# The front of a language-model tower in another order, and products two tiles wide

**Profiler page.** How to read it: one execution, slowest core, us unless ns; L and a number is a source line. 1 busy time by engine, 2 the same in 40 slices (tenths; PEclk the granted TensorE clock), 3 DMA queues, 4 the chain that set the end, 5 groups by cost and what they waited for, 6 DMA issues and landing times.

```text
span 898.3 us, 15318 instructions
## 1 busy us (share of the span) xinstructions
PE 732.9 (82%) x4818; PEld 623.5 (69%) x4819; DVE 555.7 (62%) x924; ACT 561.8 (63%) x847; POOL 520.4 (58%) x434
## 2 busy tenths in 40 slices
PE   0787977058978998899889997359999999999993
PEld 0333332047867897789778986359999999999992
DVE  2838784369979897989798995923333333333331
ACT  0257756579989998999899991034444444444430
POOL 4414265549999999999999993012333333333331
PEclk9997988579999999999999999679999999999997
DMA  6010000011111112431253150747222222222224
GB/s 131 22 27 1 2 2 1 0 47 49 60 38 57 48 49 84 147 100 49 82 148 100 58 166 1 188 118 211 35 37 39 39 37 35 35 35 35 35 29 112
DMA packets 45869, 55.87 MB, mean 62 GB/s; under 512 B 15408, under 2 KB 33328, under 8 KB 45664
## 3 DMA queue, kind: packets, MB, share of 16 engines
q1 hardware_dynamic: 37568, 42.97, 15.7%
q0 software_dynamic: 8256, 12.33, 8.3%
HBM read 45.71 MB, written 11.67 MB: 64 GB/s over the span
## 4 chain that ended last, share of the span: by engine, by line
PE 56%; ACT 18%; DVE 10%; POOL 6%; issue 5%; DMA 1%; SPq 1%; POOLq 0%; DVEq 0%; ACTq 0%
PE bank L1182 41%; ACT arena L679 7%; PE bank L1266 7%; ACT arena L685 7%; PE bank L1278 5%; DVE hT L944 2%; DVE arena L875 2%; POOL arena L465 1%; PE bank L1440 1%; DVE h_own L944 1%; POOL rstdg L452 1%; SPq L325 1%; DMA router_sb<-in_router 1%; DVE hact L865 1%; PE bank L1257 1%
## 5 line engine op out<-in xcount | busy, mean ns | idle before, releaser
L679 ACT ACTIVATE arena<-arena 128x512 f32<-128x512 f32 x256 | 181.4, 711 | 22.6 <-PE bank L1266 20.5
L685 ACT ACTIVATE arena<-arena 128x508 f32<-128x508 f32 x256 | 180.2, 706 | 11.1 <-DVE arena L925 11.1
L1266 PE MATMUL bank<-ident,arena 128*128 128x128 f32 x1024 | 159.9, 280 | 26.0 <-ACT arena L679 12.9
L549 POOL DMA_INDIRECT sums<-yt,to_u x39 | 61.9, 1587 | 174.5 <-DVE from_u L1134 86.2
L944 DVE TENSOR_TENSOR_SCAN hT<-arena,bank 128x512 f32<-128x512 f32 x128 | 152.5, 1207 | 16.4 <-PE bank L1266 8.3
L1266 PEld LDWEIGHTS bank<-ident,arena 128*128 128x128 f32 x1024 | 120.5, 144 | 50.8 <-ACT arena L679 25.4
L1182 PEld LDWEIGHTS bank<-xT,arena 128*128 128x128 f32 x1248 | 148.2, 195 | 7.2 <-ACT arena L765 3.4
L1182 PE MATMUL bank<-xT,arena 128*128 128x128 f32 x1248 | 148.7, 278 | 4.7 <-ACT xT L760 4.7
L1141 DVE TENSOR_TENSOR bank<-bank,b1T 128x512 f32<-128x512 f32 x78 | 54.6, 700 | 83.7 <-PE bank L1182 83.7
L765 ACT ACTIVATE arena<-arena 128x2048 f32 x39 | 74.5, 1910 | 37.4 <-SPq L409 29.8
L1153 DVE TENSOR_TENSOR yt<-bank,h_res 128x256 f32<-128x256 f32 x39 | 16.6, 425 | 107.4 <-PE bank L1182 107.4
(11 more groups left out here) (195 smaller groups left out, 1279.0 us busy)
## 6 DMA issues: line engine op xcount, KB each, us to landing
c_bc<-c_rows SPq DMA_DIRECT2D x64, 256.0 KB, 3.2
arena<-in_w SPq DMA_DIRECT2D x16, 1024.0 KB, 6.7
expert_in<-hact SPq DMA_DIRECT2D x4, 512.0 KB, 4.4
sums<-h_res SPq DMA_DIRECT2D x4, 512.0 KB, 5.2
arena<-in_w_in SPq DMA_DIRECT2D x1, 1024.0 KB, 5.3
h_res<-in_b SPq DMA_DIRECT2D x1, 1024.0 KB, 9.2
xt<-expert_in,from_u POOLq DMA_INDIRECT x39, 2.8
sums<-yt,to_u POOLq DMA_INDIRECT x39, 3.8
```

The costliest lines, as they stand in the source:

```text
L549: nc.gpsimd.indirect_dma_start(out=sum_dram, out_offset=bass.IndirectOffsetOnAxis(ap=to_u[k][:, :], axis=0), in_=yt[:, k, :], in_offset=No ...
L679: nc.scalar.activation(wT[:, q % WSL, j, :], dtuT[:, g % 2, j, :], ACT.Copy, scale=bT[:, j, q:q + 1]).then_inc(s["wT_ready"], 1)
L685: nc.scalar.activation(seqs(decay[u % ASL])[:, :, 1:L], seqs(dt_sb[:, g, d, :])[:, :, 1:L], ACT.Exp, scale=a_sb[:, d, n:n + 1]).then_inc(s ...
L1266: ins = nc.tensor.transpose(dbt_ps[u % DSL][:, bass.ts(j, P)], wT[:, q % WSL, j, bass.ts(d, P)], ident[:, :])
```

**Starting point.**

| | us |
|---|---|
| median of 3 runs (900.52 to 904.08) | 902.91 |
| the profiled execution, its own time | 900.15 |
| its span | 898.3 |
| busy PE / PEld | 732.9 / 623.5 |
| busy DVE / ACT / POOL | 555.7 / 561.8 / 520.4 |
| granted TensorE clock, mean | 0.935 |
| chain that ended last: PE / ACT / DVE / POOL | 56% / 18% / 10% / 6% |

**Reference program.**

```python
h = embedding[token_ids]                       # 16 sequences of 128 tokens, 256 wide
x = layernorm(h)                               # (x - mean) / sqrt(var + 1e-5)
xn = layernorm(x) * ln_w + ln_b                # a norm of the normed rows
xc, z = split(xn @ W_in.T)                     # 2 x 512 wide
xconv = silu(causal_conv4(xc) + conv_b)
dt, B, C = split(xconv @ W_xproj.T)            # 16, 16, 16
dt = softplus(dt @ W_dt.T + b_dt)
s_t = exp(dt * A) * s_(t-1) + dt * B * xconv   # 16 states for each of 512 channels
y = (sum_n s * C + xconv * Dskip) * silu(z)
h = h + x + y @ W_out.T
h = h + mixture_of_experts(layernorm(h))       # 8 experts, 2 for each token, 256 -> 1024 -> 256, gelu
```

**Modification.** In the front there is one set of statistics for each row: with its variance v, both norms come from it, the second as (x - mean) * (v(1 + eps) + eps^2)^-0.5, and h + x as a product of the second norm and a factor. The mask of the rows moves from DVE to ACT. The first five loads have a semaphore of their own. The loops over groups are unrolled and the order on each engine is new. The softplus works on 128 x 2048 at once, with the correction on DVE and the additions on POOL. The first input tiles of the scan are made beside the last group's step sizes. In the scan stage POOL multiplies two tiles in one instruction, with six buffers each. The sum is the output tensor itself, so the last copy is gone; empty slots of an expert's last tile now add their zero to real rows, whose indices a new chain of small operations works out.

```diff
-    HSL = 4
-    GSL = 5
+    HSL = 6
+    GSL = 6
-    Y_LAG = 3
+    Y_LAG = 4
-    sum_dram = nc.dram_tensor("sums", [NTOK + P, C], F32).ap()
+    sum_dram = out.rearrange("s t c -> (s t) c")
...
             sp.wait_ge(s["yt_added"], 16 * TILES)
-            sp.dma_start(out.rearrange("s t c -> (s t) c"), sum_dram[0:NTOK, :]).then_inc(s["out_stored"], 16)
-            sp.wait_ge(s["out_stored"], 16)
...
-            with pool.Fori(0, NG - 2) as g:
-                chain.enter(g, 3 * ND // 2)
-                inputs(g + 2)
-                steps(g)
-                chain.leave(NG - 2)
-            steps(NG - 2)
-            steps(NG - 1)
+            roots(0)
+            gather(2)
+            roots(1)
+            gather(3)
+            roots(2)
+            roots(3)
+            for g in range(NG - 1):
+                add_up(g, range(ND))
+            add_up(NG - 1, range(LAST_ADDS))
...
-                nc.gpsimd.tensor_tensor(g_buf[u % GSL], h_buf[u % HSL], c_bc[:, q % CSL, :],
-                                        ALU.mult).then_inc(s["g_ready"], 1)
+                nc.gpsimd.tensor_tensor(g_pair[u // 2 % 3], h_pair[u // 2 % 3], bc(c_bc[:, q % CSL, :], 1, 2, GW),
+                                        ALU.mult).then_inc(s["g_ready"], 2)
...
+            def step_log(g):
+                chain.settle()
+                nc.scalar.activation(sp_e, sp_e, ACT.Exp, scale=-1.0).then_inc(s["exp_ready"], 1)
+                act.wait_ge(s["exp_ready"], g + 1)
+                if g > 0:
+                    act.wait_ge(s["dt_ready"], g * ND)
+                nc.scalar.activation(sp_l, sp_e, ACT.Ln, bias=1.0).then_inc(s["ln_ready"], 1)
...
+            statistics_in(0)
+            norms_in(0)
+            residual_in(0)
+            statistics_in(1)
+            dve.wait_ge(s["first_in"], 16 * FIRST_LOADS)
+            convs(0)
+            norms_in(1)
+            residual_in(1)
+            statistics_in(2)
...
+            convs(2)
+            norms_in(3)
+            residual_in(3)
+            corrections(1)
+            convs(3)
+            corrections(2)
+            first_dtu()
+            first_dtuT()
+            corrections(NG - 1)
...
             turn_rows(0)
-            inputs(0, False)
-            inputs(0, True)
-            with pe.Fori(1, NG) as g:
-                turn_rows(g)
-                project(g - 1)
-                inputs(g, False)
-                steps(g - 1)
-                inputs(g, True)
-            project(NG - 1)
+            pe.wait_ge(s["first_in"], 16 * FIRST_LOADS)
+            for g in range(NG):
+                for d in range(ND):
+                    inputs(g, d, False)
+                if g > 0:
+                    steps(g - 1)
+                for d in range(ND):
+                    inputs(g, d, True)
+                if g + 1 < NG:
+                    turn_rows(g + 1)
+                if g == 0:
+                    pe.wait_ge(s["rows_clear"], 2)
+                    pe.wait_ge(s["weights_in"], 16 * LOADS)
+                project(g)
             steps(NG - 1)
```

More of the change, by code:

```diff
@@ L256, in tower_kernel @@
         picked = carve(TOPK, SEQS, E)
+        last_tile = carve(E, TILES)
+        last_of = carve(E, TILES)
+        first_free = carve(E)
+        in_last = carve(E)
+        after = carve(E)
+        of_tile = carve(TILES, E)
+        spare_t = carve(TILES)
         y_ps, dbt_ps, o_ps = psum[0:GT], psum[GT:GT + DSL], psum[7]
@@ L402, in _ @@
             sp.wait_ge(s["lists_ready"], 1)
-            for k in range(2):
-                sp.wait_ge(x_in[k], 16)
             for e in range(E):
+                if e == W2_EARLY:
+                    sp.wait_ge(s["spares_ready"], 1)
+                    for k in range(2):
+                        sp.wait_ge(x_in[k], 32)
                 if e >= W2_EARLY:
@@ new lines, in roots @@
+            def roots(g):
+                pool.wait_ge(s["stats_ready"], g + 1)
+                nc.gpsimd.tensor_tensor(rstd_in[:, g, :, :], spread_in[:, g, :, :], power[:, :, :],
+                                        ALU.pow).then_inc(s["rstd1_ready"], 1)
+                chain.then(nc.gpsimd.tensor_tensor(back_in[:, g, :], spread_in[:, g, 1, :], half_power[:, :], ALU.pow))
+                chain.settle()
+                pool.wait_ge(s["rstd1_ready"], g + 1)
+                nc.gpsimd.tensor_tensor(back_in[:, g, :], back_in[:, g, :], rstd_in[:, g, 0, :],
+                                        ALU.mult).then_inc(s["rstd_ready"], 1)
@@ L454, in past, with add_up @@
             def past():
                 pool.sem_inc(s["pool_turns"], 1)
[L460 to L474, removed]
+            def add_up(g, quarters):
+                pool.wait_ge(s["ln_ready"], g + 1)
+                pool.wait_ge(s["corr_ready"], g + 1)
+                for d in quarters:
+                    chain.then(nc.gpsimd.tensor_tensor(sp_l[:, d, :], sp_l[:, d, :], sp_t[:, d, :], ALU.add))
+                chain.settle()
+                for d in quarters:
+                    nc.gpsimd.tensor_tensor(dt_sb[:, g, d, :], dt_sb[:, g, d, :], sp_l[:, d, :],
@@ L479, in _, with products @@
             gather(1)
[L480 to L483, removed]
-            with pool.Fori(0, NG - 2) as g:
-                chain.enter(g, 3 * ND // 2)
-                inputs(g + 2)
-                steps(g)
-                chain.leave(NG - 2)
-            steps(NG - 2)
-            steps(NG - 1)
-            def product(u):
+            roots(0)
[7 more added lines that the diff above has]
+            add_up(NG - 1, range(LAST_ADDS))
+            def products(u):
                 q, d = u // ND, u % ND
@@ L522, in _ @@
                 for v in range(STEP_TILES):
-                    product(g * STEP_TILES + v)
                     if g > 0 and v in ROOT_AT:
                         root(g - 1, ROOT_AT.index(v))
+                    if v % 2 == 0:
+                        products(g * STEP_TILES + v)
                     if g + 1 < NG and v in DTU_AT:
@@ L632, in steps @@
-            def steps(g):
-                chain.settle()
-                chain.then(nc.scalar.activation(sp_e, sp_e, ACT.Exp, scale=-1.0))
-                chain.settle()
-                for d in range(ND):
-                    nc.scalar.activation(dt_sb[:, g, d, :], sp_e[:, d, :], ACT.Ln,
-                                         bias=1.0).then_inc(s["step_logged"], 1)
-            turned(0)
-            conv_starts(0)
-            conv_outs(0)
-            gates(0)
-            with act.Fori(1, NG) as g:
-                chain.enter(g - 1, ND + 1)
-                turned(g)
-                projected(g - 1)
-                conv_starts(g)
-                step_inputs(g - 1)
-                conv_outs(g)
-                steps(g - 1)
-                gates(g)
-                chain.leave(NG - 1)
@@ L655, in _, with step_in @@
-            projected(NG - 1)
-            step_inputs(NG - 1)
-            steps(NG - 1)
+            def step_in(g, d):
+                act.wait_ge(s["steps_done"], g * ND + d + 1)
+                if g > 0:
+                    act.wait_ge(s["corr_ready"], g)
+                    act.wait_ge(s["ln_ready"], g)
+                chain.then(nc.scalar.activation(sp_e[:, d, :], step_ps[d][:, :], ACT.Abs, bias=bdt_sb[:, d:d + 1]))
+                nc.scalar.activation(dt_sb[:, g, d, :], step_ps[d][:, :], ACT.Relu,
+                                     bias=bdt_sb[:, d:d + 1]).then_inc(s["step_read"], 1)
@@ new lines, in _ @@
+            mask(0)
+            mask(1)
+            act.wait_ge(s["first_in"], 16 * FIRST_LOADS)
+            turned(0)
+            for d in range(ND):
+                conv_start(0, d)
+            mask(2)
+            mask(3)
+            for d in range(ND):
+                conv_out(0, d)
+            for d in range(ND - 1):
+                gate_of(0, d)
+            turned(1)
+            gate_of(0, ND - 1)
+            project_out(0)
+            act.wait_ge(s["weights_in"], 16 * LOADS)
@@ new lines, in _ @@
+            for g in range(1, NG):
+                for d in range(ND):
+                    conv_start(g, d)
+                b_out(g - 1)
+                step_in(g - 1, 0)
+                step_in(g - 1, 1)
+                conv_out(g, 0)
+                conv_out(g, 1)
+                step_in(g - 1, 2)
+                step_in(g - 1, 3)
+                conv_out(g, 2)
+                conv_out(g, 3)
+                for d in range(ND - 1):
+                    gate_of(g, d)
+                if g + 1 < NG:
+                    turned(g + 1)
+                gate_of(g, ND - 1)
+                log_table()
+                step_log(g - 1)
+                if g == 1:
+                    act.wait_ge(s["a_bounded"], 1)
+                    nc.scalar.activation(a_sb, a_sb, ACT.Exp).then_inc(s["a_exp"], 1)
+                project_out(g)
@@ L660, in _ @@
+            b_out(NG - 1)
+            for d in range(ND):
+                step_in(NG - 1, d)
```

(141 more changed lines are left out.)

434 lines of the change are left out of this document (175 added, 259 removed).

**Effect.** Run time went down by 5.7%.

The changed kernel took 851.19 us (median of 4 runs, 848.9 to 852.27), the kernel before 902.81 us beside it: a ratio of 0.9428 with a 95% interval of 0.9399 to 0.9456, 51.6 us less. The two profiled executions span 898.3 and 850.3 us, 48.0 us apart; the rest is where each of them lies among its runs.

What follows compares the result with a forecast made beforehand. Each stage has its own limit: PE, then the step-size chain in the front; POOL, with ACT right behind, in the scan. 902.9 - 42 (front) - 2 (scan) - 8 (end) = 851 us, range 836 to 868.

Steps and rivals of the forecast that it cites:

- The front: Everything before the scan stage: a shorter tail, an earlier start and closer order on PE, together 42 us less.
- The tail: End of the front, after the last product by W_in: step sizes left behind the products take 30 us, not 59.
- One group behind: Step sizes in the front: made one group behind, leaving only the last group's work after the products, 30 us.
- The start: Beginning of the front: one statistics set fewer and PE starting before all weights come, products some 8 us sooner.
- A closer order on PE: PE's products in the front: closer order at a better clock gives perhaps 5 us.
- The better clock: PE in the front: a granted clock above 0.83, counted within the perhaps 5 us of the closer order.
- The scan stage: Scans after the front: wide products free some POOL time, but ACT is right behind, so 2 us less.
- The end: After the last add lands near 890 us: without the copy, about 8 us less.
- The new index operations: Small operations placed where the first tile is still being gathered: counted as nothing.
- The way to the other side: Scan stage: pairs starve the scan, 0.24 us more for each of 256 tiles, 61 us, giving 912; slower: chance 0.02.

**Why the prediction was right in the sum and wrong in its terms.**

**What the change did.** The main cause of the gain, and nearly half of it, is the new division of the softplus in the front. Before, POOL made half of each group's step sizes in eight narrow operations one behind the other, about 13.5 us a group, and the next group's step inputs waited for them. After, DVE makes the correction in two operations of 128 x 2048, POOL only adds (in the last group DVE adds three quarters of four), and the step inputs wait only until the exponentials have been read. With the old division put back alone the kernel took 874.4 us in place of 851.2: 23.2 of the 51.6 us. Both long stretches of the front were then as long as before, 118.6 us from PE's first instruction to the end of the last projection and 46.4 us from there to the first scan, where the kernel before had 118.1 and 46.9 and the changed one 108.9 and 30.4. In the first of them PE waited 11.6 us for the step inputs, where the kernel before had waited 13.2 us for DVE's norms: a wait of about the same size had come in place of the one that the new order took away, so there the order gains only together with the new division. Put back one at a time, the division, the second set of statistics and the late first inputs cost 23.2, 7.7 and 4.3 us by the medians, 35.2 together, against 34.7 us gained at the first scan; runs of one kernel lie up to 13 us apart, so this says only that nothing large is left over.

**The front, 42 us predicted: 34.7 us measured at the first scan.** The tail was mis-sized, and what was to shorten it was misread. The prediction took the piece at 130.0 us of the chain for the last product by W_in, and counted 59 us from there to the first weighted tile of the scan, 30 in its place, because the step sizes would be made one group behind and only the last group's would be left. The line it read is that of a helper which issues every product, and this piece was a product for the step sizes of the last group but one. By PE's timeline of the kernel before the last products by W_in ended at 142.4 us and the last projection at 145.8 us:

```profile
133.79 8.57 PE L1182 MATMUL bank<-hT,arena 128*128 128x512 f32 x16
142.20 3.60 PE L1182 MATMUL bank<-arena 128*128 128x512 f32 x8
```

From there to the first scan it was 46.9 us and became 30.4: 16.5 us gained where 29 had been counted (from the last product by W_in to the first scan it was 50.3 and became 33.8). One group behind was no change either: PE makes the step products of one group among the products by W_in of the next in both kernels. And not only the last group is left: in the changed kernel ACT runs the table loads, the exponential and the logarithm of the last group but one from 124.8 to 132.8 us, behind the last product by W_in (124.2), and PE waits 5.7 us for the copy that comes after them. That the 30.4 us agree with the 30 foreseen is luck in part. What shortened the tail is shown by putting back: with the old division, whose narrow operations had stood on the chain for the last two groups, 13.6 us each, the 30.4 us became 46.4, and with the first inputs late 38.7.

**The start, 8 us predicted: 9.1 us.** One set of statistics and a start ahead of the last weights were to bring it, and the size was right. With two sets of statistics put back alone PE starts 5.1 us later (23.8 in place of 18.7 us) and the kernel took 858.9 us, 7.7 more. The other 4 us weren't put back, but the traces show where they lie. It was DVE and not PE that had waited for all weights: before, the last of them landed at 15.2 us and DVE's first statistics started at 17.2; after, they wait only for the gathered rows and ACT's mask and start at 13.0. PE itself waited for DVE's norms in both.

**A closer order on PE, 5 us predicted: 9.1 us in the profiled execution.** PE had waited 6.7 and 6.5 us for DVE's norms ahead of the third and fourth turning and after the change did not, even with two sets of statistics, so the order removed these waits. Its waits in the kernel before (us in total, times, longest; the 27.7 is the start):

```profile
PE bank L1194 <- DVE hact L865: 40.9, 3, 27.7
```

With the old division put back this order gained nothing, as said above. The better clock that the prediction gave as a reason wasn't there in the profiled execution: 0.79 from 60 to 100 us and 0.83 from 100 to 140. In two other executions with the same work up to the last projection, those with the last copy put back and with the first inputs made late, it was 0.96 from 60 to 100 us, and PE needed 97.9 and 99.4 us to the end of the last projection in place of 108.9. So this term hangs on the execution: 9 to 20 us against the one trace of the kernel before.

**First inputs beside the last step sizes, no number of its own.** The prediction did not name this step; if it is anywhere, it is in the 30 us. With them put behind again alone, the way from the last projection to the first scan was 38.7 us in place of 30.4, so it is worth 8.3 us in the traces; by the medians the kernel took 855.5 us, 4.3 more.

**The scan stage, 2 us predicted: 12.6 us.** The reason given, that wide products relieve POOL but ACT is right behind, was half right: the width brought nothing (335.6 us from first to last scan with it, 335.8 us without it, with POOL busy 99.8 of 100 us). What moved the stage are six buffers in place of four and five (4.9 us: 340.7 against 335.8 us) and, for the 7.5 us left, most likely the new places of the side work, which were not put back alone; for both of these the prediction had no term. Where nothing but scans runs, eight tiles take 9.8 us before and after, which is 16 instructions of ACT at 0.61 us; the gain lies where side work interrupts. DVE does not set this pace: in another stretch its scans start 1.11 us apart, eight in 8.9 us (tiles 16 to 23 of the second group). Narrow products on POOL, 1.22 to 1.25 us apart, are close to it. The Trainium skill's Perfetto Trace Analysis, Identifying the Most-Contended Engine, says to find the engine with the highest occupancy and to improve that one first; this stage is a case where the trace does not bear it out, as POOL stood at 99.8% with narrow products and ACT at 98.2%, and cutting POOL's busy time from 328.4 to 312.9 us (160 to 490 us) changed 0.2 us.

**The end, 8 us predicted: 3.4 to 3.7 us.** The prediction's step "the last add lands near 890, so without the copy about 8 us less" took all that lies behind the landing for the copy. After the last add's issue 8.9 us pass even with no copy, against 12.6 before; with the copy put back they are 12.3.

**The new index operations, 0 us predicted: not parted.** From the last scan to the last add it takes 3.1 us more. Of these 1.4 are the last product being wide. The rest was not parted and may be no cost at all: five executions with the same program there took 345.6 to 347.9 us, where the kernel before took 344.8, and the changed kernel's is the longest of them. PE's clock differs there from execution to execution (from 515 to 560 us 0.66 in the changed kernel and 0.73 in the one with narrow products, which was 3.6 us shorter from the last scan to the last add).

**The way to the other side, pairs of products that starve the scan (61 us more, 912 us).** It did not happen: the scan stage got shorter by 12.6 us.

So 851 was met by luck, because errors cancelled. Counted too high were the tail of the front by 12.5 us and the end by 4.3, and 3.1 us of loss behind the scan were not counted; counted too low were the middle of the front by 4.1 us, its start by 1.1 and the scan stage by 10.6. That leaves 4 us too much, 52 against the 48.0 of the two traces; the medians gave 51.6.

**What to carry to other kernels.**

When a stage hands half-finished work to a second engine, ask what the first may not overwrite until it is done: the eight narrow operations on POOL cost PE's waits (11.6 us in two groups), through a buffer of exponentials, and only behind PE's last products their own time. An engine that is 95% or even 99.8% busy need not be the limit; look at the stretches without side work, and if their rate is another engine's, then deeper buffers (4.9 us here) can be worth more than cheaper instructions (0.2 us). Don't date a stage by the line of a shared helper; check with tile names and counts what was issued there. Removing one wait can bare another just as long, so put changes back one at a time.

**What the runs showed of the hardware.**

Two executions of the same front differed by 10.3 us. The kernel with the last copy put back has the changed kernel's program in the front; its PE starts at 19.4 us in place of 18.7, but its first scan at 147.7 us in place of 158.0. In both PE had waited 3.0 us for ACT up to about 75 us. Then the clock of the changed kernel's execution fell to half, and stayed there for 17 us though PE was busy; the other's fell later, at 80.5 us, and for 3.4 us. The whole difference lies ahead of the end of the last projection (108.9 and 97.9 us from PE's first instruction); from there to the first scan both take 30.4 us. Windows of the changed kernel, then of the one with the copy:

```profile
75.00:92.00 17.00, 16.34 (x22) 6.63 (x23) 11.45 (x21) 12.52 (x21) 8.95 (x8) 0.50 0.01 2
```

```profile
75.00:92.00 17.00, 17.00 (x44) 7.75 (x45) 11.24 (x20) 14.38 (x24) 8.23 (x7) 0.90 0.01 2
```

22 matmuls against 44 in 17 us (the 44 have some more small turnings among them), at 1.2 GHz (0.50) and mostly 2.4 GHz (0.90). Runs of one kernel lie up to 13 us apart here, so the small terms were read from stretches of the traces and not from the medians. The Trainium skill's TensorE: Matmul & The Clock Gate, What's actually happening, says that the number of slow matmuls varies from run to run of one kernel, and that for a model the penalty of the ramp is under 1% of a typical span. By the first the traces agree, as the windows above show; the second is said of the ramp, and here a fall in mid-kernel alone made 10.3 us, 1.2% of 850.

Each change between exponential and logarithm on ACT loads a table here, 1.28 us each: in the changed kernel, at 124.83 (L621, a logarithm of one column meant to come ahead), at 126.34 (the exponential) and at 129.56, ahead of L629. The early load thus bought nothing, and it stands on the chain. The Trainium skill's ScalarE: Activation LUTs, Table sets: the hidden batching unit, says that a logarithm followed by an exponential needs one load, since one set has both; this trace does not agree, with three loads for L621, L625 and L629 in each of three groups.
